# A spectral mixer on eight cores: batch statistics spread over the program, DFT folds and one split moved ahead, some squares on ScalarE

## Chip, cores and metric

The kernel runs on all 8 cores of one Trainium2 chip, as one program on each core. The metric is the device time of the slowest core in microseconds. No data passes between the cores during the run: each core gets six images, four that serve the gates of a later layer and two of its own whose result it stores.

## What is computed

The reference takes 16 images of 32 x 32 x 384. Cut to what matters here:

```python
h = einsum('bhwc,cm->bhwm', _gn(x), w_pw1)           # 384 -> 768 channels
h = star_scale * maximum(h, 0.0) ** 2 + star_bias    # relu, then square
f = fft.rfft2(h, axes=(1, 2), norm='ortho')          # 32 x 17 frequencies
o1 = relu(complex block product of f with w1, b1)    # 8 blocks of 96 channels
o2 = softshrink(complex block product of o1 with w2, b2)
y = fft.irfft2(o2, ...) + h
x1 = x + einsum('bhwm,mc->bhwc', y, w_pw2)           # 768 -> 384 channels
# second layer: gates from _gn(x1), four resized 3 x 3 stencils, added to x1
```

`_gn` is a group normalization over 32 groups of channels; it needs mean and variance of the whole image, of `x` for the first layer and of `x1` for the second.

## The kernel before

One program for each engine is written out by hand, and they meet through semaphores; the order of the Python calls in each `iteration(b)` is the order on that engine. PE is the tensor engine, DVE VectorE, ACT ScalarE, POOL GpSimd, SP the queue of the DMAs.

An image b is worked on in this order. PE multiplies sixteen tiles of 128 pixels with `w_pw1` (`pw1(b, n)`, n = 0 to 15; every product is three passes, high by high, high by low, low by high). ScalarE takes the relu of tile n into `hid` (`relu`, L968), POOL squares it in place (`square`, L1576), and VectorE turns each pair of tiles into a sum and a difference (`fold_rows(b, n)`, n odd, L1126 and L1128). Then come twelve DFT groups, (tile, parity): `transform` on PE (L619) into two PSUM banks that exist once, `fold_copy` on ScalarE (L985, one of the two banks), `fold` on VectorE (L1136, L1138, which frees the banks), and `fold_even` on VectorE or `fold_odd` on POOL for the last butterflies. Six groups stand beside the tiles 8 to 15; the other six in the steps u = 1, 2, 3, two in each (`group_of(u, 0)` and `group_of(u, 1)`).

The block products go in eight steps u = 0 to 7 with a step 8 to close. PE's layer 1 of step u (L639, L649) is followed by ScalarE's `hidden` (bias and relu to `mid`, L998, and its upper half `mid_hi`, L1000), POOL's `hidden_lo` (`mid_lo`, L1591), PE's layer 2 of step u - 1 (L669 to L671, L682), and VectorE's `shrunk` (softshrink, L1161 and L1165; four per step, two steps behind; each empties a PSUM bank that a later layer 2 product writes). `real_columns` on VectorE, `mixed_hi` on ScalarE (L1011) and `mixed_lo` on POOL (L1598) split the result of a half of the channels for the last product; a "lower third" of these is one piece of `mix_lo`.

The last product `pw2` (L702 to L704) has eight outputs of six parts each. Step 8 starts it with outputs 4 and 5, the three parts of the lower channels each, ahead of the last layer 2. `columns` (L751) and `inverse_rows` (L791) of image b - 1 stand at the start of image b on PE, and beside them VectorE adds the input (`residual`). VectorE then takes the statistics of x1 of image b - 1: six `bn_x1` (bn_stats, L1203) and one `aggregate` (L1217), in step 0 of image b. The means over the groups and the variance (L574, L1222 to L1232) use them in steps 4 to 6. SP loads the next image when the six bn_stats are done.

The first image is special: its tiles 0 to 7 are done by thirds of the channels, so that eight relus come almost together, and ScalarE also prepares weights there (`signed_weights`). The last image also does a small product and the second layer of its own image.

Of the kernel before, what the change touches and what calls it, by code (L numbers as in the profile page):

```python
# [17 lines left out]
NT = TOK // P  # L18
# [158 lines left out]
def build(nc, x, w_pw1, star, mlp1_in, mlp2_in, w_pw2, c1w, c1b, clw, clb, c2, gate_w, gate_b, tables, stencils, out, at):  # L177
    with ExitStack() as ctx:
# [144 lines left out]
        pw1_ps, relu_sb, square_sb = sem("pw1_ps"), sem("relu_sb"), sem("square_sb")  # L323
# [137 lines left out]
        OUTPUTS = [(j, k, half) for j in range(OWN) for half in range(2) for k in range(KC)]  # L461

# [106 lines left out]
        def _(pe):  # L569
# [141 lines left out]

            def pw2_first(b, j):

                if j == 0:
                    pe.wait_ge(mid_sb, 3 * UNITS * (b + 1))
                    if b == 0:
                        pe.wait_ge(w_pw2_sb, 2 * HT)
                if j == 2 and b == NI - 1:
                    pe.wait_ge(taps_sb, TAPS)
                if j >= 2:  # L720
                    pe.wait_ge(soft_sb, 4 * UNITS * b + 4 * (UNITS - 1) + j - 2)
                pw2_half(b, FIRST_ORDER[j], 0)
# [22 lines left out]
            def columns(b, j):  # L745

                i = OUT_ORDER[j]
                pe.wait_ge(pw2_sb, NP2 * b + max(j + 1, 5))
                if j >= 4:
                    pe.wait_ge(cols_sb, NP2 * b + j - 3)  # L750
                mm(tail_bank[j % 4][:, 0:C], table("col_inv0" if i == 0 else "col_inv"), spectrum_out[i],  # L751
                   start=True, stop=True).then_inc(cols_ps, 1)
# [111 lines left out]
            def iteration(b):  # L864
# [25 lines left out]
                for u in range(UNITS + 1):  # L890
# [12 lines left out]
                    for j in range(2) if last else ():  # L903
                        pw2_first(b, j)
# [56 lines left out]
        def _(act):  # L961
            fn = nc.scalar.activation

            def relu(b, n):
                m, t = divmod(n, NT)
                act.wait_ge(pw1_ps, 2 * NT * b + n + 1)
                source = bank[n] if b == 0 and n < NT else front_bank[n % 2]
                fn(hid_m[m][:, t, :], source[:, 0:HM], ACT.Relu).then_inc(relu_sb, 1)  # L968

# [147 lines left out]
        def _(dve):  # L1117
            v = nc.vector

            def fold_rows(b, n):  # L1120

                m, t = divmod(n, NT)
                upper, lower = hid_m[m][:, t - 1, :], hid_m[m][:, t, :]
                done = NT * b + n // 2 + 1
                dve.wait_ge(square_sb, 2 * done)
                v.tensor_tensor(lower, upper, lower, ALU.add).then_inc(sum_sb, 1)  # L1126
                dve.wait_ge(sum_sb, done)
                v.scalar_tensor_tensor(upper, upper, 2.0, lower, ALU.mult, ALU.subtract).then_inc(hid_ready, 1)  # L1128
# [279 lines left out]
            def iteration(b):  # L1408
# [11 lines left out]
                for n in range(NT, 2 * NT):  # L1420
# [10 lines left out]
                    if tail and n == 2 * NT - 2:  # L1431
                        bn_x1(b - 1, 0)
                for u in range(UNITS + 1):
# [4 lines left out]
                    if tail and u == 6:  # L1438
                        variance(b - 1, gv2_ps, small_bank, var2)
                    if u >= 2:  # L1440
                        shrunk(b, 4 * (u - 2))
                    if own >= 0 and u == UNITS:
                        own_bias(own, small_bank)
                    for group in group_of(u, 0):
                        fold(b, *group)
# [6 lines left out]
                    if tail:  # L1452
                        if u == 0:
                            fold_rows(b, 2 * NT - 1)
                            bn_x1(b - 1, 1)
                            for n in range(2, 2 * KC):
                                bn_x1(b - 1, n)
                            aggregate(b - 1, bn2, mv2)
# [6 lines left out]
                    if tail:  # L1465
                        if u == 7:
# [101 lines left out]
        def _(pool):  # L1568
            g = nc.gpsimd

            def square(b, n):

                m, t = divmod(n, NT)
# [19 lines left out]
            def mixed_lo(b, v):  # L1593

                before = HT * {3: 0, 2: 1, UNITS - 2: 2, UNITS - 1: 3}[v]
                for n, (tile, half) in enumerate(splits_of(v)):
# [12 lines left out]
            def iteration(b):  # L1609
# [10 lines left out]
                for u in range(1, UNITS):  # L1620
                    if 2 <= u <= HT + 1:
                        fold_odd(b, HT + u - 2)
                    if tail and u == 7:
                        rstd(b - 1, var2, rstd2)
                    hidden_lo(b, u)
                    for k in {2: (0,), 3: (1,), 4: (2,), 5: (3, 4), 6: (5,)}.get(u, ()) if not tail else ():
                        w_pw2_rest(k)
                    if u == 7:
                        mixed_lo(b, 3)
# [68 lines left out]
```

## Time and profile before

| | before |
|---|---|
| median of 3 runs | 832.99 us (832.05 to 833.27) |
| the profiled execution | 830.21 us |
| its span on the slowest core, first to last instruction | 828.1 us |
| spans of the eight cores | 825.6 to 828.1 us |
| granted clock of PE, mean | 0.992 to 0.995 of full speed |
| busy: PE / VectorE / POOL / ScalarE | 767.1 / 595.5 / 391.6 / 308.7 us |
| one image, in the middle of the run | 124.3 us (from 318.19 to 442.49, POOL's last square) |

A row of the timeline gives the start in us from the span's start, how long the instruction took, the engine, the line of the kernel, the operation, output and inputs by the program's names, the shapes, and in brackets how long the engine was idle before it and what ended that. Matmuls overlap, so their durations are longer than the distance from one to the next. Neighbouring instructions of one kind are merged to one row with a count.

### The profile page before, as it was taken

To read this page: it belongs to the slowest core of one execution; us is meant where nothing else is said; L and a number is where in the kernel's file an instruction comes from. 1 tells how busy PE (TensorE), PEld (TensorE's weight loads), DVE (VectorE), ACT (ScalarE), POOL (GpSimd) and SP (SyncE) were. 2 spreads that over 40 slices of the span, in tenths; PEclk is the share of its full clock that TensorE was granted. 3 is DMA by queue.
4 is the path that set the end of the run, shared out by engine and by line. 5 is a ranking of instruction groups with operands and counts; after the bars stand their busy time and mean duration, and the time that the engine had idled before them with its cause. 6 is when DMAs were issued, how large, how long until landed. Compare 5 with 4: busy or idle time off the path is not lost.

```text
span 827.9 us, 13332 instructions; the slowest of 8 cores (825.6 to 828.1 us)
## 1 busy us (share of the span) xinstructions
PE 767.1 (93%) x4846; PEld 651.1 (79%) x4846; DVE 595.5 (72%) x1419; ACT 308.7 (37%) x629; POOL 391.6 (47%) x552
## 2 busy tenths in 40 slices
PE   1979899999999999999999999999999999999986
PEld 1967669897779897779897779897778898777953
DVE  5678867468977468977468977468977578975455
ACT  2345441424451424451424451424451424453112
POOL 1448646156546156546156546156546156646000
PEclk9999999999999999999999999999999999999989
DMA  9512100420300430300420300420300420030004
GB/s 238 96 33 75 34 2 21 154 83 15 98 21 21 153 84 15 97 21 21 154 83 14 98 22 21 158 79 14 98 21 21 153 77 21 21 98 21 8 1 152
DMA packets 31667, 54.15 MB, mean 65 GB/s; under 512 B 9812, under 2 KB 21268, under 8 KB 31476
## 3 DMA queue, kind: packets, MB, share of 16 engines
q1 hardware_dynamic: 31604, 53.31, 22.1%
q8 instruction: 39, 0.64, 0.3%
q14 instruction: 24, 0.20, 0.1%
HBM read 32.25 MB, written 11.01 MB: 52 GB/s over the span
## 4 chain that ended last, share of the span: by engine, by line
PE 63%; DVE 17%; issue 6%; POOL 6%; DMA 3%; ACT 3%; SPq 1%; DVEq 0%; POOLq 0%; ACTq 0%
PE bank L619 6%; PE bank L639 5%; PE bank L702 5%; PE bank L704 5%; PE bank L703 5%; PE bank L649 4%; PE bank L590 4%; PE bank L592 4%; PE bank L591 4%; PE bank L682 4%; POOL mix_lo L1598 4%; PE bank L751 3%; PE bank L791 3%; PE bank L669 2%; DVE stat L1203 2%
## 5 line engine op out<-in xcount | busy, mean ns | idle before, releaser
L1576 POOL TENSOR_TENSOR hid<-hid 128x384 f32<-128x384 f32 x96 | 89.7, 938 | 193.8 <-ACT hid L968 193.8
L1591 POOL TENSOR_TENSOR mid_lo<-mid,mid_hi 128x288 fp32r<-128x288 f32 (+1 forms) x144 | 111.5, 780 | 131.3 <-ACT mid_hi L1000 128.6
L702 PE MATMUL bank<-w_pw_hi,mix_hi 128*128 128x384 f32 x288 | 100.2, 348 | 7.0 <-POOL mix_lo L1598 7.0
L1598 POOL TENSOR_TENSOR mix_lo<-mix_soft,mix_hi 128x512 fp32r<-128x512 f32 x72 | 90.5, 1293 | 30.3 <-ACT mix_hi L1011 30.3
L619 PE MATMUL bank<-tab,hid 128*128 128x136 f32 x576 | 82.2, 285 | 18.4 <-DVE mix L1138 15.4
L639 PE MATMUL bank<-spec,w 96*128 96x288 f32 (+1 forms) x384 | 98.4, 399 | 0.0
L704 PE MATMUL bank<-w_pw_hi,mix_lo 128*128 128x384 f32 x288 | 96.8, 336 | 0.0
L703 PE MATMUL bank<-w_pw_lo,mix_hi 128*128 128x384 f32 x288 | 96.8, 336 | 0.0
L619 PEld LDWEIGHTS bank<-tab,hid 128*128 128x128 f32 x576 | 72.1, 190 | 31.0 <-issue 21.3
L590 PE MATMUL bank<-w_pw_hi,xn_hi 128*128 128x384 f32 x264 | 93.2, 353 | 0.0
L592 PE MATMUL bank<-w_pw_hi,xn_lo 128*128 128x384 f32 x264 | 88.7, 336 | 0.0
L591 PE MATMUL bank<-w_pw_lo,xn_hi 128*128 128x384 f32 x264 | 88.6, 336 | 0.0
L968 ACT ACTIVATE hid<-bank 128x384 f32<-128x384 f32 x96 | 47.1, 491 | 101.8 <-PE bank L592 95.1
L1126 DVE TENSOR_TENSOR hid<-hid 128x384 f32<-128x384 f32 x48 | 35.3, 736 | 64.9 <-POOL hid L1576 64.4
L639 PEld LDWEIGHTS bank<-spec,w 96*128 96x128 f32 x384 | 69.4, 189 | 15.7 <-issue 4.4
L998 ACT ACTIVATE mid<-bank,bias1x 128x288 f32<-128x288 f32 (+1 forms) x96 | 46.8, 488 | 82.3 <-PE bank L639 82.3
L1165 DVE SCALAR_TENSOR_TENSOR mix_soft<-bank,below_at,mix_soft 96x288 f32<-96x288 f32 (+1 forms) x144 | 71.6, 497 | 5.1
L1161 DVE SCALAR_TENSOR_TENSOR mix_soft<-bank,bias,spec 96x288 f32<-96x288 f32 (+1 forms) x144 | 70.4, 489 | 3.2 <-PE bank L682 3.2
L985 ACT ACTIVATE mix<-bank 128x272 f32<-128x272 f32 x72 | 28.7, 398 | 101.7 <-PE bank L619 101.6
L702 PEld LDWEIGHTS bank<-w_pw_hi,mix_hi 128*128 128x128 f32 x288 | 54.1, 188 | 12.8 <-POOL mix_lo L1598 8.1
L1000 ACT ACTIVATE mid_hi<-mid 128x288 fp32r<-128x288 f32 (+1 forms) x144 | 62.0, 431 | 4.6
L669 PE MATMUL bank<-mid_hi,w2x_hi 128*96 128x288 f32 (+1 forms) x192 | 59.3, 309 | 3.9 <-POOL mid_lo L1591 1.6
(181 smaller groups left out, 1632.6 us busy)
## 6 DMA issues: line engine op xcount, KB each, us to landing
xin<-in_x SPq DMA_DIRECT2D x33, 512.0 KB, 6.7
by_row<-mix SPq DMA_DIRECT2D x40, 192.0 KB, 5.3
spec<-by_row SPq DMA_DIRECT2D x40, 192.0 KB, 3.9
spec<-spec SPq DMA_DIRECT2D x36, 136.0 KB, 2.3
mix_soft<-spec SPq DMA_DIRECT2D x36, 72.0 KB, 2.0
mix_soft<-spec SPq DMA_DIRECT2D x36, 64.0 KB, 2.0
x_last<-in_x SPq DMA_DIRECT2D x3, 512.0 KB, 6.9
out<-xin SPq DMA_DIRECT2D x6, 256.0 KB, 2.2
```

The source lines that it names most:

```text
L590: mm(o, hi, w_pw1_hi[:, k, cols], start=(k == 0), stop=False)
L591: mm(o, hi, w_pw1_lo[:, k, cols], start=False, stop=False)
L592: i = mm(o, xn_lo[:, k, t], w_pw1_hi[:, k, cols], start=False, stop=(k == KC - 1))
L619: i = mm(col_bank[t // 2][:, t % 2 * 2 * NFOLD:(t % 2 + 1) * 2 * NFOLD], hid_m[m][:, 2 * t + 1 - parity, j * P:(j + 1) * P], fold_table_sb ...
L639: t = mm(o, w1_of[r][:, kb, 0:P], spec[:, slot(kb), r, lo:hi], start=(r == 0), stop=(r == 1))
L669: mm(o, w2x_hi[:, kb, cols], upper, start=True, stop=False)
L702: mm(o, hi, w_pw2_hi[:, k, :], start=(k == 0), stop=False)
L703: mm(o, hi, w_pw2_lo[:, k, :], start=False, stop=False)
L704: t = mm(o, lo, w_pw2_hi[:, k, :], start=False, stop=(k == 2 * HT - 1))
L1576: g.tensor_tensor(r, r, r, ALU.mult).then_inc(square_sb, 1)
L1591: g.tensor_tensor(mid_lo[at_], mid[at_], mid_hi[u // 4][at_], ALU.subtract).then_inc(mid_lo_sb, 1)
L1598: g.tensor_tensor(kept_of(mix_lo[tile], half), kept_of(mix_soft[tile], half), kept_of(mix_hi[:, tile], half), ALU.subtract).then_inc(mix_s ...
```

## The change

It touches six places.

1. `on_scalar(b, n)`: tile 15 of every image, and tiles 1, 3, 5, 7 of the first, are squared by ScalarE right after their relu. POOL skips them, and `fold_rows` waits for two semaphores.
2. The six `bn_x1` of x1 no longer stand together: two ahead of the last `fold_rows`, one behind it, two behind the first fold of step 1, the sixth and the aggregate behind `fold_even` of that step.
3. In step 3 the first fold stands ahead of `shrunk(4)`.
4. In step 7 POOL makes the first piece of `mix_lo` ahead of `hidden_lo(7)`.
5. PE's first parts of the last product alternate between outputs 4 and 5: both parts of piece 0, then both of piece 1, then of piece 2 (`pw2_two`).
6. `columns(b, j)` waits for 2, 2, 4, 5, 5, 6, 7, 8 outputs instead of 5, 5, 5, 5, 5, 6, 7, 8.

```diff
+        def on_scalar(b, n):
+            return n == 2 * NT - 1 or b == 0 and n < NT and n % 2 == 1
...
+            def pw2_two(b):
+                pe.wait_ge(mid_sb, 3 * UNITS * (b + 1))
+                if b == 0:
+                    pe.wait_ge(w_pw2_sb, 2 * HT)
+                for k in range(HT):
+                    for i in FIRST_ORDER[0:2]:
+                        pw2_part(b, i, k)
...
-                pe.wait_ge(pw2_sb, NP2 * b + max(j + 1, 5))
+                pe.wait_ge(pw2_sb, NP2 * b + (2, 2, 4, 5, 5, 6, 7, 8)[j])
...
-                    for j in range(2) if last else ():
-                        pw2_first(b, j)
+                    if last:
+                        pw2_two(b)
...
+                if on_scalar(b, n):
+                    act.wait_ge(relu_sb, 2 * NT * b + n + 1)
+                    fn(hid_m[m][:, t, :], hid_m[m][:, t, :], ACT.Square).then_inc(square_act_sb, 1)
...
-                    if tail and n == 2 * NT - 2:
-                        bn_x1(b - 1, 0)
+                    for i in range(2) if tail and n == 2 * NT - 2 else ():
+                        bn_x1(b - 1, i)
...
+                    for group in group_of(u, 0) if u == 3 else ():
+                        fold(b, *group)
                     if u >= 2:
                         shrunk(b, 4 * (u - 2))
...
-                    for group in group_of(u, 0):
+                    for group in group_of(u, 0) if u != 3 else ():
                         fold(b, *group)
...
                             fold_rows(b, 2 * NT - 1)
-                            bn_x1(b - 1, 1)
-                            for n in range(2, 2 * KC):
-                                bn_x1(b - 1, n)
-                            aggregate(b - 1, bn2, mv2)
+                            bn_x1(b - 1, 2)
+                        if u == 1:
+                            bn_x1(b - 1, 3)
+                            bn_x1(b - 1, 4)
...
+                        if u == 1:
+                            bn_x1(b - 1, 5)
+                            aggregate(b - 1, bn2, mv2)
...
+                    if u == 7:
+                        mixed_lo(b, 3, slice(0, 1))
                     hidden_lo(b, u)
...
-                        mixed_lo(b, 3)
+                        mixed_lo(b, 3, slice(1, HT))
                         mixed_lo(b, 2)
```

**VectorE, second image, from the last fold_rows on (steps 0 and 1).** The hid rows are fold_rows(15), the mix rows the folds of the two groups of step 1. Before:

```order
L1203 BN_STATS stat<-xin 128x6
L1126 TENSOR_TENSOR hid<-hid 128x384
L1128 SCALAR_TENSOR_TENSOR hid<-hid 128x384
L1203 BN_STATS stat<-xin 128x6 x5
L1217 BN_AGGR mv<-stat 128x2 x3
L1136 TENSOR_TENSOR mix<-bank,mix 128x272
L1138 TENSOR_TENSOR mix<-bank,mix 128x272
L1136 TENSOR_TENSOR mix<-bank,mix 128x272
L1138 TENSOR_TENSOR mix<-bank,mix 128x272
```

With the change (the lines' numbers are 17 higher here):

```order
L1220 BN_STATS stat<-xin 128x6 x2
L1143 TENSOR_TENSOR hid<-hid 128x384
L1145 SCALAR_TENSOR_TENSOR hid<-hid 128x384
L1220 BN_STATS stat<-xin 128x6
L1153 TENSOR_TENSOR mix<-bank,mix 128x272
L1155 TENSOR_TENSOR mix<-bank,mix 128x272
L1220 BN_STATS stat<-xin 128x6 x2
L1153 TENSOR_TENSOR mix<-bank,mix 128x272
L1155 TENSOR_TENSOR mix<-bank,mix 128x272
```

One bn_stats moved ahead of fold_rows(15), three and the aggregate behind the first fold.

**POOL and PE, second image on POOL, first on PE, steps 7 and 8.** mid_lo is hidden_lo, gst the normalization's power, mix_lo_53 to _55 the three lower pieces. POOL before:

```order
L1591 TENSOR_TENSOR mid_lo<-mid,mid_hi_52 128x256 x3
L1591 TENSOR_TENSOR mid_lo<-mid,mid_hi_52 128x288 x3
L1607 TENSOR_TENSOR gst<-gst,small 128x1
L1591 TENSOR_TENSOR mid_lo<-mid,mid_hi_52 128x256 x3
L1598 TENSOR_TENSOR mix_lo_53<-mix_soft_59,mix_hi 128x512
L1598 TENSOR_TENSOR mix_lo_54<-mix_soft_60,mix_hi 128x512
L1598 TENSOR_TENSOR mix_lo_55<-mix_soft_61,mix_hi 128x512
```

POOL with the change:

```order
L1615 TENSOR_TENSOR mid_lo<-mid,mid_hi_52 128x256 x3
L1615 TENSOR_TENSOR mid_lo<-mid,mid_hi_52 128x288 x3
L1631 TENSOR_TENSOR gst<-gst,small 128x1
L1622 TENSOR_TENSOR mix_lo_53<-mix_soft_59,mix_hi 128x512
L1615 TENSOR_TENSOR mid_lo<-mid,mid_hi_52 128x256 x3
L1622 TENSOR_TENSOR mix_lo_54<-mix_soft_60,mix_hi 128x512
L1622 TENSOR_TENSOR mix_lo_55<-mix_soft_61,mix_hi 128x512
```

The first piece stands ahead of hidden_lo(7). PE's first nine matmuls of the last product before (bank6 is output 4, bank7 output 5):

```order
L702 MATMUL bank6<-w_pw2_hi,mix_hi_50 128x384
L703 MATMUL bank6<-w_pw2_lo,mix_hi_50 128x384
L704 MATMUL bank6<-w_pw2_hi,mix_lo_0_53 128x384
L702 MATMUL bank6<-w_pw2_hi,mix_hi_50 128x384
L703 MATMUL bank6<-w_pw2_lo,mix_hi_50 128x384
L704 MATMUL bank6<-w_pw2_hi,mix_lo_1_54 128x384
L702 MATMUL bank6<-w_pw2_hi,mix_hi_50 128x384
L703 MATMUL bank6<-w_pw2_lo,mix_hi_50 128x384
L704 MATMUL bank6<-w_pw2_hi,mix_lo_2_55 128x384
```

and with the change:

```order
L711 MATMUL bank6<-w_pw2_hi,mix_hi_50 128x384
L712 MATMUL bank6<-w_pw2_lo,mix_hi_50 128x384
L713 MATMUL bank6<-w_pw2_hi,mix_lo_0_53 128x384
L711 MATMUL bank7<-w_pw2_hi,mix_hi_50 128x384
L712 MATMUL bank7<-w_pw2_lo,mix_hi_50 128x384
L713 MATMUL bank7<-w_pw2_hi,mix_lo_0_53 128x384
L711 MATMUL bank6<-w_pw2_hi,mix_hi_50 128x384
L712 MATMUL bank6<-w_pw2_lo,mix_hi_50 128x384
L713 MATMUL bank6<-w_pw2_hi,mix_lo_1_54 128x384
```

Where three parts of output 4 took the pieces 0, 1, 2, now two parts of two outputs share a piece.

**ScalarE, first image, from the last split of the input on.** hid<-bank is a relu, hid<-hid a square, mix<-bank the copy of a DFT group. Before:

```order
L1019 ACTIVATE xn_hi<-mid 128x1024
L968 ACTIVATE hid<-bank 128x384 x11
L985 ACTIVATE mix<-bank 128x272
L968 ACTIVATE hid<-bank 128x384
L985 ACTIVATE mix<-bank 128x272
```

With the change:

```order
L1035 ACTIVATE xn_hi<-mid 128x1024
L981 ACTIVATE hid<-bank 128x384 x2
L984 ACTIVATE hid<-hid 128x384
L981 ACTIVATE hid<-bank 128x384 x2
L984 ACTIVATE hid<-hid 128x384
L981 ACTIVATE hid<-bank 128x384 x2
L984 ACTIVATE hid<-hid 128x384
L981 ACTIVATE hid<-bank 128x384 x2
L984 ACTIVATE hid<-hid 128x384
L981 ACTIVATE hid<-bank 128x384 x3
L1001 ACTIVATE mix<-bank 128x272
```

Four squares stand between the first eight relus.

## Rows read from the trace of the kernel before

**Rows 1.** The page, part 1: busy us (share of the span) and instructions of each engine.

```profile
PE 767.1 (93%) x4846; PEld 651.1 (79%) x4846; DVE 595.5 (72%) x1419; ACT 308.7 (37%) x629; POOL 391.6 (47%) x552
```

**Rows 2.** Waits of PE, whole span: us in total, times, longest us.

```profile
PE bank L619 <- DVE mix L1138: 15.4, 15, 1.8
PE bank L702 <- POOL mix_lo L1598: 7.0, 16, 0.5
```

**Rows 3.** Timeline of PE, fourth image: start, us, instruction [idle before, releaser].

```profile
445.09 1.19 PE L619 MATMUL bank<-tab,hid 128*128 128x136 f32 x8
...
449.32 1.17 PE L619 MATMUL bank<-tab,hid 128*128 128x136 f32 x8 [1.31 <-DVE mix L1138]
...
465.11 1.17 PE L619 MATMUL bank<-tab,hid 128*128 128x136 f32 x8 [0.44 <-DVE mix L1138]
...
475.30 0.33 PE L669 MATMUL bank<-mid_hi,w2x_hi 128*96 128x256 f32 x1 [0.41 <-POOL mid_lo L1591]
```

**Rows 4.** Timeline of PE at u = 8, fourth image, then sixth image.

```profile
494.47 0.41 PE L702 MATMUL bank<-w_pw_hi,mix_hi 128*128 128x384 f32 x1 [0.46 <-POOL mix_lo L1598]
...
499.03 0.28 PE L669 MATMUL bank<-mid_hi,w2x_hi 128*96 128x256 f32 x1
...
746.42 0.45 PE L702 MATMUL bank<-w_pw_hi,mix_hi 128*128 128x384 f32 x1 [0.45 <-POOL mix_lo L1598]
```

**Rows 5.** Timeline of PE, first image, the first DFT group.

```profile
41.37 1.19 PE L619 MATMUL bank<-tab,hid 128*128 128x136 f32 x8 [1.84 <-DVE hid L1128]
```

**Rows 6.** Timeline of VectorE, fourth image, u = 0 to 2.

```profile
442.68 0.69 DVE L1203 BATCH_NORM_STATS2 stat<-xin 128x6 f32<-128x512 f32 x1
...
444.96 3.05 DVE L1203 BATCH_NORM_STATS2 stat<-xin 128x6 f32<-128x512 f32 x5
...
451.01 0.44 DVE L1136 TENSOR_TENSOR mix<-bank,mix 128x272 f32<-128x272 f32 x1 [1.84 <-ACT mix L985]
...
455.88 0.44 DVE L1136 TENSOR_TENSOR mix<-bank,mix 128x272 f32<-128x272 f32 x1 [0.88 <-ACT mix L985]
```

**Rows 7.** Timeline of ScalarE and POOL, fourth image, the last tile's relu and square.

```profile
441.92 0.49 ACT L968 ACTIVATE hid<-bank 128x384 f32<-128x384 f32 x1 [1.07 <-PE bank L592]
442.89 0.50 ACT L998 ACTIVATE mid<-bank,bias1x 128x288 f32<-128x288 f32 x1 [0.48 <-PE bank L639]
...
442.49 0.96 POOL L1576 TENSOR_TENSOR hid<-hid 128x384 f32<-128x384 f32 x1 [0.73 <-ACT hid L968]
```

**Rows 8.** Timeline of ScalarE and VectorE, fourth image, u = 3 and 4.

```profile
463.04 0.40 ACT L985 ACTIVATE mix<-bank 128x272 f32<-128x272 f32 x1 [2.67 <-PE bank L619]
...
463.16 0.47 DVE L1161 SCALAR_TENSOR_TENSOR mix_soft<-bank,bias,spec 96x256 f32<-96x256 f32 x1
...
474.63 0.51 DVE L1165 SCALAR_TENSOR_TENSOR mix_soft<-bank,below_at,mix_soft 96x288 f32<-96x288 f32 x1
```

**Rows 9.** Groups of ScalarE by line: the table load (count, busy us, mean ns).

```profile
L1097 ACT ACT_TABLE_LOAD x1 | 1.3, 1283 | 0.7 <-PEq L1685 0.7
```

**Rows 10.** Timeline of ScalarE and POOL, fourth image, u = 6 and 7.

```profile
486.82 1.66 ACT L1011 ACTIVATE mix_hi<-mix_soft 128x512 fp32r<-128x512 f32 x3
...
490.46 1.60 POOL L1591 TENSOR_TENSOR mid_lo<-mid,mid_hi 128x256 fp32r<-128x256 f32 x2 [2.08 <-ACT mid_hi L1000]
...
493.04 2.52 POOL L1598 TENSOR_TENSOR mix_lo<-mix_soft,mix_hi 128x512 fp32r<-128x512 f32 x2
```

**Rows 11.** Timeline of VectorE beside POOL's mix_lo, fourth image.

```profile
511.73 1.21 DVE L1226 TENSOR_TENSOR gst<-gst 128x3 f32<-128x3 f32 x1
```

**Rows 12.** First image: VectorE and ScalarE timeline; then busy us by engine, PEclk, DMA share.

```profile
32.45 1.17 DVE L1126 TENSOR_TENSOR hid<-hid 128x384 f32<-128x384 f32 x1 [6.39 <-POOL hid L1576]
...
43.78 0.54 DVE L1126 TENSOR_TENSOR hid<-hid 128x384 f32<-128x384 f32 x1
...
54.50 0.52 ACT L1051 ACTIVATE spec<-spec 128x384 f32<-128x384 f32 x1
...
46.00:52.00 6.00, 6.00 (x40) 5.49 (x41) 4.68 (x16) 1.78 (x4) 2.78 (x6) 1.00 0.00 0
```

More of the change, by code:

```diff
@@ L322, in build @@
         xn_whole, xn_hi_sb, split_hi = sem("xn_whole"), sem("xn_hi_sb"), sem("split_hi")
-        pw1_ps, relu_sb, square_sb = sem("pw1_ps"), sem("relu_sb"), sem("square_sb")
+        pw1_ps, relu_sb, square_sb, square_act_sb = sem("pw1_ps"), sem("relu_sb"), sem("square_sb"), sem("square_act_sb")
         sum_sb, hid_ready = sem("sum_sb"), sem("hid_ready")
@@ L461, in build, with squared_by @@
         OUTPUTS = [(j, k, half) for j in range(OWN) for half in range(2) for k in range(KC)]
+        def on_scalar(b, n):
+            return n == 2 * NT - 1 or b == 0 and n < NT and n % 2 == 1
+        def squared_by(scalar, b, n):
+            per_image = [sum(on_scalar(a, t) == scalar for t in range(2 * NT)) for a in range(b)]
+            return sum(per_image) + sum(on_scalar(b, t) == scalar for t in range(n + 1))
         block = ctx.enter_context(nc.Block())
@@ L710, in pw2_half @@
                     pw2_part(b, i, k)
+            def pw2_two(b):
[5 more added lines that the diff above has]
+                        pw2_part(b, i, k)
             def pw2_first(b, j):
[L714 to L717, printed above, removed]
                 if j == 2 and b == NI - 1:
                     pe.wait_ge(taps_sb, TAPS)
-                if j >= 2:
-                    pe.wait_ge(soft_sb, 4 * UNITS * b + 4 * (UNITS - 1) + j - 2)
+                pe.wait_ge(soft_sb, 4 * UNITS * b + 4 * (UNITS - 1) + j - 2)
                 pw2_half(b, FIRST_ORDER[j], 0)
@@ L1124, in fold_rows @@
                 done = NT * b + n // 2 + 1
-                dve.wait_ge(square_sb, 2 * done)
+                ge(dve, square_sb, squared_by(False, b, n))
+                ge(dve, square_act_sb, squared_by(True, b, n))
                 v.tensor_tensor(lower, upper, lower, ALU.add).then_inc(sum_sb, 1)
@@ L1571, in square @@
             def square(b, n):
+                if on_scalar(b, n):
+                    return
                 m, t = divmod(n, NT)
@@ L1591, in hidden_lo, with mixed_lo @@
                     g.tensor_tensor(mid_lo[at_], mid[at_], mid_hi[u // 4][at_], ALU.subtract).then_inc(mid_lo_sb, 1)
-            def mixed_lo(b, v):
+            def mixed_lo(b, v, some=slice(0, HT)):
                 before = HT * {3: 0, 2: 1, UNITS - 2: 2, UNITS - 1: 3}[v]
-                for n, (tile, half) in enumerate(splits_of(v)):
+                for n, (tile, half) in list(enumerate(splits_of(v)))[some]:
                     pool.wait_ge(mix_hi_sb, SPLITS * b + before + n + 1)
```

## The prediction, made before the changed kernel ran

> **What bounds the kernel now.** I read the page's busy times first: the tensor engine (PE) is busy 93% of the span, VectorE 72%, the others less [rows 1] (PEld is PE's own weight load). So PE's idle time is what there is to win, and the list of PE's waits says where most of it lies: 15.4 us before DFT groups behind VectorE's fold ("mix L1138"), and 7.0 us in 16 waits at the first parts of the last product, behind POOL's mix_lo [rows 2]. Then I read the timeline of each place.
>
> Images 1 to 5 repeat a pattern; the image shown is the fourth. PE waits 1.31 us before the second DFT group of step u = 1 and 0.44 us before the last group, in u = 3; in u = 4 it waits 0.41 us [rows 3]. That last row names POOL's mid_lo, but the piece this product needs had been made long before; the product also needs the bank that VectorE's shrunk(11) empties, and that ends at 475.14, just before PE resumes at 475.30 [rows 3, 8]. At u = 8 PE waits for three pieces of mix_lo, 0.46 us for the first, 0.44 on average [rows 2, 4]. The first image has a wait of 1.84 us at its first DFT group and others behind it [rows 5]. So PE is the bound, and at these places a chain through VectorE or POOL.
>
> VectorE's rows show why PE waits 1.31 us: after fold_rows(15) it runs five bn_stats (3.05 us) and three aggregates, and only then the fold that frees the DFT banks. Afterwards it is idle for 1.84 us and for 0.88, and from 455.88 on it works without a pause until 475.14 [rows 6, 8].
>
> **Part 1: last square on ScalarE, statistics spread.** In times of the fourth image:
> - The last relu ends at 442.41; POOL's square ran from 442.49 to 443.45, and VectorE's addition followed at once [rows 7]. The nearest row for a ScalarE square is a 128x384 activation between SBUF tensors, 0.52 us [rows 12]: it ends at 442.96.
> - VectorE cannot use that, because a second bn_stats now stands ahead of fold_rows(15). The first ends at about 443.36; one more is 3.05 / 5 = 0.61 [rows 6]. The addition starts at about 443.98, 0.5 later than before, and so does the first DFT group: 445.6 instead of 445.09 [rows 3].
> - PE then runs on. Its layer 1 ended at 449.32 - 1.31 = 448.0, now at 448.5. The first group ends at 445.6 + 1.19 = 446.8, its copy (0.40) at 447.3, its fold (0.9) at 448.2, before PE wants it [rows 3, 8]. So 1.31 us is gone and 0.5 is paid: PE is **0.8 us earlier**.
> - The square delays ScalarE's hidden(0, 0), which began at 442.89 after 0.48 us of idle time [rows 7], by 0.1: its result was there at 443.4 and PE went on after 443.7. Nothing.
> - What is late next is the last statistic and the aggregate (0.61 + 0.35), now ahead of shrunk(0). VectorE's idle 0.88 us ahead of 455.88 takes that up: shrunk(0) ended at 455.0, now at 455.0 - 0.8 + 0.96 = 455.2 at the latest, and the next fold's copy is there at 455.1 [rows 6].
> - SP's load of the next image waits for the sixth statistic too. It stands in SP's queue behind the moves of tile 3, and POOL finishes that tile after VectorE's part of it. Nothing.
>
> **Part 2: the fold of u = 3 ahead of shrunk(4).** VectorE reaches this point at 463.16 - 0.8 = 462.4, but the copy that the fold needs ends at 463.44 - 0.8 = 462.6 [rows 8]. VectorE idles 0.3 us, PE's wait of 0.44 is gone, but the end of the unbroken chain, for which PE waits in u = 4, comes at 475.14 - 0.8 + 0.3. PE resumes there 0.5 us earlier than at 475.30, and the 0.44 is lost again. I count parts 1 and 2 as **0.5 us an image, five times: 2.5**. Bounds: 0, if VectorE's folds meet POOL's work at a worse moment; 1.3, if the whole wait goes.
>
> **Part 3: the last product's first parts.** Before, hidden_lo(7) and then the pieces of mix_lo, 2.52 / 2 = 1.26 us each, stand in a row on POOL, and PE takes each piece as it comes: from 494.47 - 0.46 = 494.0 to 499.03 [rows 4, 10]. Now the first piece goes ahead of hidden_lo(7). ScalarE has made its input by 487.4 (the first of three in 1.66 us), and POOL is idle from 488.38 to 490.46 [rows 10]: the piece runs from 488.4 to 489.65 and costs POOL nothing. PE now takes two parts per piece, 1.05 us of work each. The pieces are there at 489.65, 494.3 and 495.6; PE wants them at 494.0, 495.25 and 496.3. No wait is left: six parts of three matmuls at 0.174 us and 0.2 to start are 3.33 us instead of 5.03. Saved: 1.70. The layer 2 behind it needs hidden_lo(7), finished at 493.1 as before. The lower thirds on POOL end one piece earlier.
>
> Against it: the piece may run beside the end of VectorE's real_columns, whose operations read two SBUF tensors. Such operations stand still beside POOL here: one on 3 columns took 1.21 us beside mix_lo, as long as a piece [rows 11]. VectorE's next four shrunk can then come up to 1.25 us later, and PE, which takes their banks one after another, can wait for what its slack doesn't cover. No row shows that slack; I bound the wait by 0 and 0.4 and take **1.6 us an image** (1.3 to 1.7) for images 0 to 4. The Trainium skill (SBUF — State Buffer, section Who interferes with whom) says that whichever of the two engines issues first holds the shared ports for its whole instruction while the other is blocked. By that rule alone the delay is certain and 1.3 to 1.4 would be the value; the trace agrees in the 3-column row.
>
> In the last image a small product stands ahead and one piece only is late (0.45 [rows 4]). In the others waits of 1.32 cost 1.70 with the restarts, so this is worth **0.6** (0.4 to 0.9). The sum is 5 x 1.6 + 0.6 = 8.6.
>
> **Part 4: the first image's squares 1, 3, 5, 7 on ScalarE.** VectorE's eight operations of fold_rows(1) to (7) run from 32.45 to 41.3 beside POOL's squares, 1.1 us each; the next ones, alone, take 0.54 [rows 5, 12]. Now two tiles take ScalarE 0.49 + 0.49 + 0.52 = 1.5 us and POOL one square. VectorE's start came after two POOL squares in a row; with the second beside the first it is at most 0.96 [rows 7], I take 0.6, earlier. If its operations keep 1.1 us, that is all; if they run at ScalarE's pace, they end at 31.85 + 4.5 + 1.2 = 37.6, 3.7 earlier. Between: POOL held VectorE up 0.55 us per square, so with four to five squares instead of eight the operations take 4.4 + 2.2 to 2.8 = 6.6 to 7.2 us and end at 38.5 to 39.0. I take **2.6 us**. PE has its waits here to give: five in this image, 15.4 - 5 x 1.75 = 6.65 us [rows 2, 3]. PE's product for the stencils waits for relu 6, which now stands behind three squares (1.6 us): hidden by the 1.84. ScalarE's work on the weights (the 54.50 row) needs constants by DMA; no DMA ran from 46 to 52 us, so they have landed by then [rows 12]. Part 2 I count as nothing in this image.
>
> The new waits of the columns product cost and give nothing: PE's list of waits has no row of that line.
>
> **Sum.** 2.5 + 8.6 + 2.6 = 13.7 us. The profiled execution took 830.21 us (span 828.1): 816.5. The median of the runs shown is 832.99, 2.8 above it: **819.3**. With all lower bounds (0 + 6.9 + 0.6) 825.5, with all upper ones (6.5 + 9.4 + 3.7) 813.4. About 0.2%, 1.7 us, can be told from no change.
>
> **Rivals.**
> - VectorE is the bound. From 455.88 on it has no idle time, and the new order may bring some. Then parts 1 and 2 give 0 and the first image 0.6: 832.99 - 8.6 - 0.6 = 823.8, and 825 if POOL's early piece costs the full 0.4 too. For it: the wait in u = 4. Against: 2.7 us of idle time before the chain. 0.13.
> - The time saved at u = 8 is lost again behind a later chain; 5.1 are left: 827.9. For it: a second split on ScalarE and POOL follows. Against: that chain starts when PE ends layer 2, so it moves along. 0.07.
> - Slower: Square lies in another activation table than Relu and Copy. A load takes 1.28 us [rows 9]. A load before and one after the square put hidden(0, 0) at 442.41 + 0.52 + 2.57 = 445.5, 2.6 us later, of which PE feels 2.3; 2.3 less the 0.8 won behind it is 1.5, five times 7.5. In the first image ScalarE's 1.5 us step grows by 2.57, four times 10.3 less 2.6: 7.7. Less 8.6: 6.6 slower, 839.6. It decides as soon as one load is added. Against: one load serves Relu, Copy, Identity and Exp here, and ScalarE's instructions of the changed kernel hold no second. 0.03. The Trainium skill (ScalarE: Activation LUTs, section Table sets: the hidden batching unit) asks to batch calls by table set; by that the change pays only if Square shares Relu's set, and no run so far shows a Square.
> - No change, the time coming back piece by piece, 833: 0.03; other slower cases 0.01.
>
> **Numbers.** Forecast 0.73, within 814 to 823. The range 813 to 825 holds it and half of the first rival, about 0.8. Faster 0.92 (forecast, the first two rivals less 0.01), same 0.04, slower 0.04.
>
> **What would show it.** In the profile after: no wait behind mix_lo in PE's list, or one small wait in u = 7 in its place; the second DFT group of u = 1 without a wait, the first 0.3 to 0.5 us later; 0.5 to 0.9 us of waits left in u = 4; VectorE's first eight operations below 0.9 us each; one table load. I am wrong if u = 8 still shows three waits, if the eight operations still take 8.9 us, or if the steady image shrinks by less than 1.4 us.

## The result

| | before | after |
|---|---|---|
| median of 4 runs each | 832.52 us (831.2 to 833.27) | 810.16 us (808.89 to 811.58) |
| ratio | | 0.9733, 95% interval 0.9715 to 0.9751 |
| profiled execution / span of its slowest core | 830.21 / 828.1 us | 810.28 / 808.3 us |
| spans of the cores | 825.6 to 828.1 us | 804.2 to 808.3 us |

The change makes the kernel 22.4 us faster. I had forecast 819.3 us, 13.7 us of gain. The direction was right, the size was not, and the range of 813 to 825 missed the time as well. In five of the experiments one or two executions took longer, with some cores at a lower granted clock (down to 0.81); the ratios below leave these out, so that of experiment 2 rests on two executions.

Of the profile after, first the page's busy times:

```profile
PE 763.9 (95%) x4846; PEld 652.5 (81%) x4846; DVE 590.2 (73%) x1419; ACT 312.5 (39%) x639; POOL 385.8 (48%) x542
```

And of the list of PE's waits (us in total, times, longest) these rows:

```profile
PE bank L628 <- DVE mix L1155: 5.0, 5, 1.8
...
PE bank L678 <- DVE mix_soft L1182: 2.7, 7, 0.4
PE bank L628 <- DVE hid L1145: 2.5, 10, 0.3
PE bank L678 <- DVE spec L1182: 1.8, 6, 0.4
```

Lines are 9 higher on PE and 17 on VectorE than in [rows 2]. The wait behind the fold went from 15.4 us to 5.0, all of it in the first image; the one behind mix_lo is gone. Small waits for hid (fold_rows) and in u = 4 are left.

To see where the rest lies, I set PE's instructions of both traces side by side and looked for the rows at which the difference of their start times changes. It changes at few places, by the same amount in every image. Such a change I call a step:

| place | predicted | step, before to after |
|---|---|---|
| first DFT group of u = 1, images 1 to 5 | +0.5 us | +0.13 |
| second group of u = 1 | -1.31 | -1.45 |
| last group in u = 3, waits of u = 4, together | +0.3 | -0.17 (-0.58, then +0.25 and +0.16) |
| first parts at u = 8, images 0 to 4 | -1.6 | -1.87 |
| the same, last image | -0.6 | -0.71 |
| first image: first and second DFT group | -2.6 | -2.79 |
| first image: u = 3 and 4 | 0 | -0.68 |

Together 5 x (0.13 - 1.45 - 0.17) - 5 x 1.87 - 0.71 - 2.79 - 0.68 = -21.0 us. The profiled core of after started later: its first product stands at 12.22 us, 10.96 before, and the lag is 1.7 us ahead of the first DFT group. That makes -19.3; the spans differ by 19.8, and the remaining 0.5 us is not traced to a place.

PE's timeline after, fourth image, answers to [rows 3]:

```profile
434.82 1.19 PE L628 MATMUL bank<-tab,hid 128*128 128x136 f32 x8 [0.29 <-DVE hid L1145]
...
437.61 1.17 PE L628 MATMUL bank<-tab,hid 128*128 128x136 f32 x8
...
452.79 1.16 PE L628 MATMUL bank<-tab,hid 128*128 128x136 f32 x8
...
462.40 0.33 PE L678 MATMUL bank<-mid_hi,w2x_hi 128*96 128x256 f32 x1 [0.29 <-DVE spec L1182]
...
463.38 0.33 PE L678 MATMUL bank<-mid_hi,w2x_hi 128*96 128x256 f32 x1 [0.41 <-DVE mix_soft L1182]
...
481.80 0.29 PE L691 MATMUL bank<-mid_lo,w2y_hi 64*96 64x288 f32 x2
482.02 0.45 PE L711 MATMUL bank<-w_pw_hi,mix_hi 128*128 128x384 f32 x1
...
485.25 0.28 PE L678 MATMUL bank<-mid_hi,w2x_hi 128*96 128x256 f32 x1
```

From the first to the second group it takes 437.61 - 434.82 = 2.79 us; before it took 449.32 - 445.09 = 4.23. The difference is 1.44, more than the 1.31 that the row named as idle: matmuls in a row overlap (inside a group they start 0.12 us apart and take 0.28 each), and across a pause they do not. At u = 8, 485.25 - 482.02 = 3.23 us are left of 499.03 - 494.47 + 0.46 = 5.02 [rows 4].

VectorE after, fourth image (answers to [rows 6]; 431.80 is the end of fold_rows(13), 433.63 and 434.20 are the last fold_rows, 457.01 to 459.12 is fold_even of u = 3):

```profile
431.80 0.71 DVE L1145 SCALAR_TENSOR_TENSOR hid<-hid 128x384 f32<-128x384 f32 x1
432.44 1.27 DVE L1220 BATCH_NORM_STATS2 stat<-xin 128x6 f32<-128x512 f32 x2
433.63 0.53 DVE L1143 TENSOR_TENSOR hid<-hid 128x384 f32<-128x384 f32 x1
434.20 0.57 DVE L1145 SCALAR_TENSOR_TENSOR hid<-hid 128x384 f32<-128x384 f32 x1
...
451.72 0.44 DVE L1153 TENSOR_TENSOR mix<-bank,mix 128x272 f32<-128x272 f32 x1 [0.22 <-ACT mix L1001]
...
457.01 0.80 DVE L481 TENSOR_TENSOR spec<-mix 128x136 f32<-128x136 f32 x2
...
459.12 0.21 DVE L1166 TENSOR_SCALAR spec<-spec,small 128x1 f32<-128x1 f32 x1
```

The same operations in the trace of before:

```profile
443.48 0.81 DVE L1126 TENSOR_TENSOR hid<-hid 128x384 f32<-128x384 f32 x1
444.32 0.71 DVE L1128 SCALAR_TENSOR_TENSOR hid<-hid 128x384 f32<-128x384 f32 x1
...
468.42 1.30 DVE L472 TENSOR_TENSOR spec<-mix 128x136 f32<-128x136 f32 x2
...
471.04 0.21 DVE L1149 TENSOR_SCALAR spec<-spec,small 128x1 f32<-128x1 f32 x1
```

Nothing was edited in these operations, and they became shorter: the last fold_rows from 0.81 + 0.71 to 0.53 + 0.57 us, fold_even of u = 3 from 2.62 to 2.11. What changed is what GpSimd does beside them. GpSimd after:

```profile
431.31 1.54 POOL L481 TENSOR_TENSOR spec<-mix 128x136 f32<-128x136 f32 x2
...
433.66 0.69 POOL L485 TENSOR_TENSOR spec<-mix 128x68 f32<-128x68 f32 x1
...
456.01 0.73 POOL L1615 TENSOR_TENSOR mid_lo<-mid,mid_hi 128x256 fp32r<-128x256 f32 x1 [1.33 <-ACT mid_hi L1016]
457.17 0.98 POOL L481 TENSOR_TENSOR spec<-mix 128x136 f32<-128x136 f32 x2 [0.42 <-DVE mix L1155]
...
476.43 1.49 POOL L1622 TENSOR_TENSOR mix_lo<-mix_soft,mix_hi 128x512 fp32r<-128x512 f32 x1
```

And GpSimd before, the start of fold_odd and the last hidden_lo of u = 3:

```profile
443.40 1.22 POOL L472 TENSOR_TENSOR spec<-mix 128x136 f32<-128x136 f32 x2
...
468.34 0.73 POOL L1591 TENSOR_TENSOR mid_lo<-mid,mid_hi 128x256 fp32r<-128x256 f32 x1 [1.90 <-ACT mid_hi L1000]
```

Without the last square GpSimd does fold_odd (431.31 to 434.35) one square earlier, and only its last operation still meets VectorE's addition; now GpSimd's takes longer (0.69 us, others of its kind 0.33). In u = 3 the last hidden_lo (456.01) runs beside VectorE's fold, which reads PSUM; before, at 468.34, it ran beside the start of fold_even.

### The profile page after: what moved, and what is told of

It reads as the page before. It is cut to its first block, busy times and chain, and to the rows that moved or that the text cites. A ratio compares the mean times of both kernels' runs of the same rounds, so it can differ in the third digit from the quotient of the medians.

```text
span 808.3 us, 13379 instructions; the slowest of 8 cores (804.2 to 808.3 us)
## 1 busy us (share of the span) xinstructions
PE 763.9 (95%) x4846; PEld 652.5 (81%) x4846; DVE 590.2 (73%) x1419; ACT 312.5 (39%) x639; POOL 385.8 (48%) x542
## 4 chain that ended last, share of the span: by engine, by line
PE 64%; DVE 24%; issue 7%; ACT 2%; POOL 2%; DMA 1%; SPq 0%; DVEq 0%; POOLq 0%; ACTq 0%
PE bank L648 7%; PE bank L628 6%; PE bank L711 5%; PE bank L713 5%; PE bank L712 5%; PE bank L691 5%; PE bank L658 4%; PE bank L599 3%; PE bank L601 3%; PE bank L600 3%; PE bank L764 3%; PE bank L678 3%; DVE mix_soft L1182 2%; DVE hid L1143 2%; PE bank L679 2%
## 5 line engine op out<-in xcount | busy, mean ns | idle before, releaser
L1600 POOL TENSOR_TENSOR hid<-hid 128x384 f32<-128x384 f32 x86 | 79.4, 923 | 192.3 <-ACT hid L981 192.3
L1615 POOL TENSOR_TENSOR mid_lo<-mid,mid_hi 128x288 fp32r<-128x288 f32 (+1 forms) x144 | 113.3, 791 | 117.4 <-ACT mid_hi L1016 114.2
L1143 DVE TENSOR_TENSOR hid<-hid 128x384 f32<-128x384 f32 x48 | 32.0, 667 | 64.1 <-POOL hid L1600 57.7
L1027 ACT ACTIVATE mix_hi<-mix_soft 128x512 fp32r<-128x512 f32 x72 | 40.0, 619 | 46.4 <-DVE mix_soft L1196 44.8
```

The lines of the kernel that those rows point to most:

```text
L1615: g.tensor_tensor(mid_lo[at_], mid[at_], mid_hi[u // 4][at_], ALU.subtract).then_inc(mid_lo_sb, 1)
```

## The experiments

Each is the changed kernel with one thing undone or moved. Times are ratios to the kernel before, beside 0.9733 of the changed kernel; 0.001 is 0.83 us, and two ratios differ for certain only from about 0.003 on. Finer differences are read as steps between the traces of the experiment and of the changed kernel.

**1. The last square back on GpSimd.**

```diff
-            return n == 2 * NT - 1 or b == 0 and n < NT and n % 2 == 1
+            return b == 0 and n < NT and n % 2 == 1
```

> The changed kernel, with the square of tile 15 back on GpSimd (the first image's four squares stay on ScalarE). Theory 1: the square's move was worth something I did not price: it let GpSimd do its fold_odd one square earlier, so that VectorE's last fold_rows no longer ran beside it and took 0.53 + 0.57 us instead of 0.81 + 0.71. Undone, fold_odd runs beside the last fold_rows again; that pair takes about 1.5 us, PE's wait at the first DFT group of u = 1 grows from 0.28 us to about 0.65, five images lose 0.3 to 0.4 us each: about 812 us. Theory 2 (as in the prediction: VectorE comes to the last fold_rows after the square in any case, and cannot use its move): the wait stays 0.28 us and the time 810.2 us within 0.7.

Ratio 0.9763 (0.9742 to 0.9783). The end of fold_rows(13), VectorE's two bn_stats and the last fold_rows in it, fourth image:

```profile
434.55 0.56 DVE L1145 SCALAR_TENSOR_TENSOR hid<-hid 128x384 f32<-128x384 f32 x1
435.02 1.28 DVE L1220 BATCH_NORM_STATS2 stat<-xin 128x6 f32<-128x512 f32 x2
436.22 0.85 DVE L1143 TENSOR_TENSOR hid<-hid 128x384 f32<-128x384 f32 x1
437.11 0.57 DVE L1145 SCALAR_TENSOR_TENSOR hid<-hid 128x384 f32<-128x384 f32 x1
```

The addition takes 0.85 us again and PE waits 0.44 us at the first group, so the mechanism of theory 1 is there. Its size is not: each step is 0.15 us, not 0.3 to 0.4, and 0.3 in the first image, 1 us in all. Theory 1 left out the other side: with the square on ScalarE the earlier fold_odd meets the end of fold_rows(13), which takes 0.71 us (431.80 above) instead of 0.56 here. So 0.32 us won on the last fold_rows stands against 0.15 lost just ahead of it. The ratio is 2.5 us higher than that of the changed kernel; the slowest core of this profile also has 2.0 us of waits for a DMA that the changed kernel's has not (last section). The square alone explains little.

**2. The first fold of u = 3 behind shrunk(4) again.**

```diff
-                    for group in group_of(u, 0) if u == 3 else ():
-                        fold(b, *group)
...
-                    for group in group_of(u, 0) if u != 3 else ():
+                    for group in group_of(u, 0):
```

> The changed kernel, with the first fold of u = 3 behind shrunk(4) again. Theory 1: the order gave more than the prediction's nothing, because VectorE's fold_even of u = 3 then starts later against GpSimd's hidden_lo and fold_odd and takes 2.1 us instead of 2.6, so that the chain for which PE waits in u = 4 ends about 0.5 us earlier. Undone, fold_even takes 2.6 us again, the 0.44 us wait in u = 3 is back and PE's waits in u = 4 stay near what they are: 0.4 to 0.6 us in each of five images, 0.7 in the first, together 2.7 to 3.7 us, 813 to 814. Theory 2 (the prediction's step: the wait that goes in u = 3 comes back in u = 4): the wait of 0.44 us appears in u = 3, the waits of u = 4 shrink by as much, and the time is 809 to 811 us.

Ratio 0.976 (0.9739 to 0.978). VectorE's fold_even of u = 3 in it:

```profile
459.06 1.30 DVE L481 TENSOR_TENSOR spec<-mix 128x136 f32<-128x136 f32 x2
...
461.67 0.21 DVE L1166 TENSOR_SCALAR spec<-spec,small 128x1 f32<-128x1 f32 x1
```

And PE's last group, in the same step:

```profile
455.74 1.17 PE L628 MATMUL bank<-tab,hid 128*128 128x136 f32 x8 [0.44 <-DVE mix L1155]
```

fold_even takes 2.61 us again, as theory 1 has it. But of the 0.5 to 0.6 us lost in u = 3, PE gets 0.41 back in u = 4, as theory 2 has it: 0.17 us net in each of five images, 0.64 in the first, 1.5 us in all. Each theory had half of it.

**3. The statistics where they were.**

```diff
-                    for i in range(2) if tail and n == 2 * NT - 2 else ():
-                        bn_x1(b - 1, i)
+                    if tail and n == 2 * NT - 2:
+                        bn_x1(b - 1, 0)
...
-                            bn_x1(b - 1, 2)
-                        if u == 1:
-                            bn_x1(b - 1, 3)
-                            bn_x1(b - 1, 4)
+                            for n in range(1, 2 * KC):
+                                bn_x1(b - 1, n)
+                            aggregate(b - 1, bn2, mv2)
...
-                        if u == 1:
-                            bn_x1(b - 1, 5)
-                            aggregate(b - 1, bn2, mv2)
```

> The changed kernel, with the statistics of x1 where they were (one bn_stats ahead of the last fold_rows, five and the aggregate behind it); the square on ScalarE, the fold order of u = 3 and the split stay. Theory 1: the last fold_rows starts 0.56 us earlier and runs beside GpSimd's fold_odd for a part; five bn_stats, the aggregate and the fold follow, the second DFT group of u = 1 starts 4.3 us after fold_rows' end, 1.0 us later than in the changed kernel, and what lies behind moves along: 5 us, about 815 us; PE's list shows a wait of 0.9 to 1.0 us before that group. Theory 2: the whole step of 1.46 us that the trace shows at that group belongs to the spread alone: five times 1.46, 817.5 us. The prediction's terms (1.31 won, 0.5 paid, half of it lost again in u = 4) would make it 812.7.

Ratio 0.9788 (0.9768 to 0.9808), 4.6 us more. PE's two groups of u = 1:

```profile
436.24 1.19 PE L628 MATMUL bank<-tab,hid 128*128 128x136 f32 x8
...
440.24 1.17 PE L628 MATMUL bank<-tab,hid 128*128 128x136 f32 x8 [1.07 <-DVE mix L1155]
```

The first group comes 0.36 us earlier and the second loses 1.21: 0.85 an image, 4.3 us by steps. This is theory 1 (1.07 us of wait where 0.9 to 1.0 was expected); theory 2, 7.3 us, falls. The expectations of experiments 4 and 9 have these two as 0.46 and 0.75, which the traces do not bear out.

**4. Statistics and last square back together** (the edits of 1 and 3).

> The changed kernel, with the statistics where they were and the square of tile 15 on GpSimd, both at once (the order of u = 3, the split and the first image's squares stay). Theory 1: each of the two covers a part of what the other gives. Undone alone, the square cost 0.15 us an image in the trace and the statistics 0.75; undone together they cost what the traces of before and after differ by at u = 1, 1.33 us an image: 6.7 us and 0.3 in the first image, 817 us. Theory 2: their costs add up: 0.9 us an image, 4.8 us in all, 815 us.

Ratio 0.982 (0.9795 to 0.9845), 7.2 us more; the steps at u = 1 are -0.14 and +1.45, 1.31 an image, with 0.3 in the first 6.9 us in all, and PE waits 1.31 us again, as in [rows 3]. Alone the two cost 0.15 + 0.85. That is theory 1: each covers a part, 0.3 us, of what the other gives: an earlier square moves fold_rows ahead, and all statistics behind it too; spread statistics no longer stand in the way.

**5. The split at u = 8: both edits, or one of them, undone.**

```diff
-                    if u == 7:
-                        mixed_lo(b, 3, slice(0, 1))
...
-                        mixed_lo(b, 3, slice(1, HT))
+                        mixed_lo(b, 3)
...
-                for k in range(HT):
-                    for i in FIRST_ORDER[0:2]:
+                for i in FIRST_ORDER[0:2]:
+                    for k in range(HT):
```

Both:

> The changed kernel, with the first lower piece behind hidden_lo(7) and outputs 4 and 5 one after the other again. Theory 1: the step of 1.87 us at u = 8 that the traces show for five images, and 0.7 for the last, belongs to these two edits alone and moves nothing else: 10.1 us, 820.2 us, three waits of about 0.45 us at u = 8 again. Theory 2: a part of it came with the earlier end of VectorE's chain in u = 4 to 7 and stays: less than 8.6 us (below 818.8). Theory 3: GpSimd's early piece held up VectorE; undone, the four shrunk behind real_columns run sooner and the loss is smaller than 10.1 by what PE waits for them: no row of PE's waits in u = 7 shows any, so I expect none.

Only PE's order (GpSimd's piece stays early):

> The changed kernel, with GpSimd's early first piece, but PE takes outputs 4 and 5 one after the other. Theory 1: both edits of the split are needed. The pieces are there at 489.65, 494.3 and 495.6 in the times of the kernel before; PE's part 1 starts at 494.0, part 2 at 494.55, part 3 is wanted at 495.1 and waits 0.5 us and a restart of 0.15: 0.65 of the 1.87 us are lost, in five images, about 0.3 in the last: 3.5 us, 813.7 us, with one wait of about 0.4 us at u = 8 in each of five images. Theory 2: the early piece alone does it (no wait): 810.2 us. In either case the trace shows GpSimd's piece in u = 7 as before.

Only GpSimd's piece (PE's order stays):

> The changed kernel, with PE's alternating order, but GpSimd's first piece behind hidden_lo(7). Theory 1: PE takes two parts, 1.05 us, per piece of 1.26 us: a first wait of 0.46 us, then two of about 0.2, with three restarts of 0.17: 1.3 us of the 1.87 are lost in five images, 0.7 in the last: 7 us, 817.3 us. Theory 2: alternating alone does nearly all, as two parts cover a piece: the loss is the first wait alone, 0.6 us each, 3.7 us, 813.9.

Ratios 0.9861 (0.9846 to 0.9876), 0.9779 (0.9757 to 0.9802) and 0.9777 (0.9751 to 0.9803): 10.7, 3.8 and 3.7 us more. The steps are 1.9 us, 0.65 and 0.87 in each of images 0 to 4; in the last image 0.8 with both undone and nothing with one. PE at u = 8 with only GpSimd's early piece has one row with a wait:

```profile
487.32 0.44 PE L711 MATMUL bank<-w_pw_hi,mix_hi 128*128 128x384 f32 x1 [0.37 <-POOL mix_lo L1622]
```

With only PE's order it has this one:

```profile
485.19 0.41 PE L711 MATMUL bank<-w_pw_hi,mix_hi 128*128 128x384 f32 x1 [0.47 <-POOL mix_lo L1622]
```

The early piece alone gives 1.2 of 1.87 us and leaves one wait, at the third piece. The order alone gives 1.0 and leaves one at the first; then two parts nearly cover a piece (0.12 and 0.21 lost), less than theory 1 had. Of the three kernels, the one with both undone and the one with PE's order undone follow their theory 1; the third lies nearer its theory 2.

**6. The first image's squares back on GpSimd.**

```diff
-            return n == 2 * NT - 1 or b == 0 and n < NT and n % 2 == 1
+            return n == 2 * NT - 1
```

> The changed kernel, with the first image's squares 1, 3, 5, 7 back on GpSimd (tile 15 stays on ScalarE). Theory 1: PE's first two waits behind VectorE in this image shrank by 2.0 and 0.8 us through these squares alone; undone, VectorE's eight operations take 8.9 us again, the wait at the first DFT group is back near 1.8 us and the time is 2.8 us longer: 813.0 us. Theory 2: a part of the gain is lost behind later waits of this image (five of 0.2 to 1.75 us are left), so that undoing it costs less: 1 to 2 us, 811 to 812.

Ratio 0.9779 (0.9762 to 0.9797), 3.8 us more; the steps are +2.00 and +0.79 us, with waits of 1.84 and 1.77 us as before the change. Theory 1.

**7. The old waits of the columns product.**

```diff
-                pe.wait_ge(pw2_sb, NP2 * b + (2, 2, 4, 5, 5, 6, 7, 8)[j])
+                pe.wait_ge(pw2_sb, NP2 * b + max(j + 1, 5))
```

> The changed kernel, with the old waits of the columns product (5, 5, 5, 5, 5, 6, 7, 8 outputs). Theory 1, as in the prediction: these waits cost and give nothing, as PE has no idle time at that line before or after: 810.2 us within 1, and no step between the traces at the start of an image. Theory 2: the earlier waits let PE start the columns of image b - 1 while VectorE still empties outputs 6 to 8; undone, PE waits up to one emptying, 0.55 us, in each of six images: 813.5 us.

Ratio 0.9726 (0.9704 to 0.9748), and no step at the columns. That edit does nothing that a trace or a time shows.

**8. fold_even of u = 3 behind the four shrunk of u = 4.**

```diff
                     for group in group_of(u, 1):
                         fold(b, *group)
-                        fold_even(b, group[0])
+                        if u != 3:
+                            fold_even(b, group[0])
+                    for group in group_of(3, 1) if u == 4 else ():
+                        fold_even(b, group[0])
```

> The changed kernel, with fold_even of u = 3 moved behind shrunk(8) to (11), in u = 4. It asks whether the two waits of PE left in u = 4 (0.29 and 0.41 us, about 1.0 with the restarts) are set by the length of VectorE's chain. Theory 1: they are; the shrunk operations start about 1.7 us sooner, at the end of layer 2's last product, both waits go, PE gains 0.7 to 1.0 us in each of five images and 1.0 to 1.3 in the first: 804 to 806 us. Theory 2: what fold_even makes is wanted in u = 5, or GpSimd's fold_odd now stands beside other operations of VectorE, and the wait comes back one or two steps later: 809 to 811 us. Slower, if the result is wanted by PE within u = 4: above 812.

Ratio 0.9689 (0.9655 to 0.9723). The waits of u = 4 are gone from PE's list; the steps there are -1.1 us in each of five images and -1.7 in the first. Theory 1 for these images: VectorE's chain is what PE waits for in u = 4. It is not free. In the first image 0.57 us comes back behind a hidden_lo, and in the last 1.43: there mixed_hi in u = 7 waits for a transfer, and ScalarE's work behind it is late for PE. ScalarE's row in the last image:

```profile
714.88 1.67 ACT L1027 ACTIVATE mix_hi<-mix_soft 128x512 fp32r<-128x512 f32 x3 [2.70 <-DMA mix_soft<-spec]
```

And PE's, behind it:

```profile
716.96 1.08 PE L658 MATMUL bank<-spec,w 96*64 96x256 f32 x8 [1.41 <-ACT mid L1014]
```

**9. One bn_stats ahead of the last fold_rows instead of two**, alone and with 8.

```diff
-                    for i in range(2) if tail and n == 2 * NT - 2 else ():
-                        bn_x1(b - 1, i)
+                    if tail and n == 2 * NT - 2:
+                        bn_x1(b - 1, 0)
...
+                            bn_x1(b - 1, 1)
                             bn_x1(b - 1, 2)
```

Alone:

> The changed kernel, with only one bn_stats ahead of the last fold_rows (fold_even of u = 3 stays where it is). Theory 1: PE's 0.28 us before the first DFT group of u = 1 goes, 0.46 us with the restart, in five images, and the chain through u = 2 to 4 moves along: 2.3 us less, 807.9 us, with the waits of u = 4 unchanged. Theory 2: VectorE's chain for u = 4 does not move, and the waits there grow by as much: 810.2 us.

With 8:

> The kernel with fold_even of u = 3 in u = 4, and besides only one bn_stats ahead of the last fold_rows instead of two (the second goes behind it). Theory 1: the second bn_stats costs PE a wait of 0.28 us and a restart at the first DFT group of u = 1, 0.46 us in the trace with the statistics back; VectorE waits for ScalarE's copies behind it, so that its chain moves along: 5 times 0.46, 2.3 us less than with fold_even moved alone (805.3 to 809.3): 803 to 806 us. Theory 2: the last fold_rows then starts beside GpSimd's fold_odd and runs 0.4 us longer, which takes it all back: 806 to 808 us, with the wait still there.

Ratios 0.9708 (0.9687 to 0.9729) and 0.9651 (0.9627 to 0.9676). In both the step at the first group is -0.36 us an image, 1.8 us in all where theory 1 had 2.3; the waits of u = 4 do not grow, and fold_rows takes 0.54 + 0.57 us. That is theory 1 by the traces; alone, the gain of 0.0025 is too small for the ratios to show. With both edits the kernel is faster than the changed one by 0.0082, 6.8 us, more than the two intervals leave open.

## Why the prediction missed

Right, for images 1 to 5 and u = 8: which waits go and why. No wait is left behind mix_lo; the second group of u = 1 has none; 0.70 us of waits stand in u = 4; the columns' waits did nothing (experiment 7). VectorE's eight operations of the first image take 6.6 us (33.63 to 40.23), 0.83 each; the first and the last of the eight:

```profile
33.63 0.56 DVE L1143 TENSOR_TENSOR hid<-hid 128x384 f32<-128x384 f32 x1 [6.42 <-ACT hid L984]
...
39.67 0.56 DVE L1145 SCALAR_TENSOR_TENSOR hid<-hid 128x384 f32<-128x384 f32 x1
```

ScalarE's groups by line still hold one table load (count, busy us, mean ns):

```profile
L1113 ACT ACT_TABLE_LOAD x1 | 1.3, 1283 | 0.7 <-PEq L1711 0.7
```

So Square came without a second load, and the slower rival fell. The Trainium skill's rule to batch calls by table set (ScalarE: Activation LUTs, section Table sets: the hidden batching unit) had no price here. The rival in which VectorE is the bound fell with the steps of u = 1, which arrive whole at u = 3. The rival that loses u = 8 again fell with experiment 5.

Wrong: **"parts 1 and 2 as 0.5 us an image, five times: 2.5".** The steps give 1.49 an image, above my upper bound of 1.3, and 0.68 in the first, 8.1 us in all. The 1.0 us an image that was missing, piece by piece:
- "0.5 later than before, and so does the first DFT group": it was 0.13, 0.37 less. I added one bn_stats to VectorE's row and kept 0.81 + 0.71 us for fold_rows behind it. But those 1.52 us were a price beside GpSimd's fold_odd, which began 0.08 us ahead of the addition before (443.40) and 2.3 us ahead after. Experiment 1 shows 0.15 of the 0.37 to be the square's. The rest is there without it: the second bn_stats delays the addition by 0.40 us instead of 0.5 (436.22 - 435.02 against 443.48 - 442.68 [rows 6]), and the pair is 0.1 shorter.
- "1.31 us is gone": 1.45. Experiment 4 puts a 1.31 us wait back, and PE loses 1.45. In part 3 I had counted such restarts; here I had not.
- "the 0.44 is lost again", with 0.3 on top: instead 0.17 was won. I took the chain from 455.88 on as fixed and added VectorE's pause (0.22 us, as forecast nearly). But fold_even became 0.5 us shorter because it slid against GpSimd's hidden_lo. Experiment 2 shows both, and that the exchange between u = 3 and u = 4 is otherwise as I had it.
- "Part 2 I count as nothing in this image": 0.68 in the first. Its wait at the last group of u = 3 (1.13 us before, 0.21 after) I had left out.

The first three make 0.37 + 0.14 + 0.47 = 0.98.

Mis-sized: **part 3**, 1.6 us, measured 1.87. "No wait is left" held in u = 7 as well. The delay of VectorE that I bounded by 0.4 did not come: VectorE's real_columns run in the same times as before, and GpSimd's piece paid, 1.49 us instead of 1.26 (476.43 above). Part 4 (2.6, measured 2.8) was near.

What VectorE and GpSimd cost each other was read too narrowly. I had priced it for the first image's fold_rows (0.55 us a square) and bounded it for GpSimd's early piece; for the last fold_rows and for fold_even, which the change shifts against GpSimd too, I had no price, and only the lower bound of part 2 speaks of such a meeting. In the rows the one that begins second pays. Before, fold_odd began 0.08 us ahead of VectorE's addition, which took 0.81 us; after, the addition began 0.03 us ahead of GpSimd's operation, took 0.53, and GpSimd's took 0.69 instead of 0.33. In the kernel of experiment 9 alone two operations of fold_odd run beside the whole of fold_rows, and begin 0.05 and 0.11 us behind it; they pay, and VectorE's take 0.54 and 0.57:

```profile
433.61 0.67 POOL L483 TENSOR_TENSOR spec<-mix 128x68 f32<-128x68 f32 x1
434.24 0.64 POOL L484 TENSOR_TENSOR spec<-mix 128x68 f32<-128x68 f32 x1
```

And hidden_lo beside VectorE's fold from PSUM held nothing up: it took 0.73 us (456.01), the two operations of the fold beside it 0.43 and 0.44. The Trainium skill (SBUF — State Buffer, section Who interferes with whom) says that issue order decides who blocks, and that a VectorE instruction with at most one SBUF input, outside the 2-port perf modes, does not contend. The trace agrees with both, in these rows.

Last, **the step from the profiled execution to the median.** I added 2.8 us, since the median before lay that far above its profiled execution. After, the median lies 0.1 below. With the right terms the sum would still have read 830.2 - 21.0 + 2.8 = 812.0. So of the 9.1 us between forecast and result 7.3 lie in the terms and 2.9 in this step, and 1.1 go the other way, mostly with the later start of the profiled core. The last section shows what such a difference can be made of.

## What to carry to other kernels

- A duration taken from a trace is the duration beside what the other engine did at that moment. Where a change shifts two engines that work on SBUF against each other, list every pair of operations that no longer meets, or newly meets, and price each both ways.
- The idle time that a row names is here less than what the wait costs on PE: 1.31 us cost 1.45, the 0.29 at the first group of u = 1 cost 0.36 (experiment 9), and the 0.41 in u = 4 cost 0.62 (experiment 8).
- Two edits can cover the same loss (experiment 4). Undo them one at a time and together before giving either its share; and after a wait is gone, ask what is late next: here it was fold_even, and moving it gave 1.1 us in each of five images by the steps and, with what two images gave back, 3.7 us by the ratios, whose intervals just overlap.

## What the runs showed besides

PE's first inverse_rows product of an image waits for a DMA in some images, on some cores, and not in others. Of PE's waits before the change, core 6:

```profile
PE bank L791 <- DMA spec<-by_row: 2.0, 2, 1.4
```

And in the kernel with both edits of the split undone, core 2:

```profile
PE bank L804 <- DMA spec<-by_row: 2.7, 2, 2.4
```

In the profiled executions 4 of 8 cores have such a wait before the change, 2 after, all 8 in experiment 2; per core it is 0 to 2.7 us in all. The cores also start at different times: PE's first product stands between 10.55 and 12.80 us in the two profiles. The metric is the slowest core, so both can be in a time, as some 2 us that no step of the program explains. The slowest cores of the profiles before and after had no such wait; in ten of the twelve experiments' profiles the slowest core had 0.7 to 2.5 us of it. Why the transfer is late on some cores is open.
